# Load order, position of the residual and x requests, and the order of VectorE's and ScalarE's work in a fused 1x1-conv block on one core

## What was changed

W1 is requested ahead of x of image 0, and ScalarE and VectorE take the rows of W1 first and the group norm of image 0 between and behind them. The residual and the next x are requested later in their jobs, behind the broadcasts of the reciprocal deviation. In step 7 of a Strassen job VectorE does the block sum, the operand and the T sum before the square sum, and ScalarE's gelu stands before its square. The SE rows of image b move from steps 5, 6 and 7 to steps 6 and 7. One turn of W2 goes a third of a step on.

```diff
@@ -143,7 +143,7 @@
 
 W2_PIECES = ["W11", "W12", "W22", "S1", "S3", "S2", "S4"]
 W2_TURN = {(0, 7, 1): (0, 1), (1, 1, 0): (2, 3), (1, 3, 2): (4, 5), (1, 4, 1): (6, 7), (1, 5, 1): (8, 9),
-           (1, 6, 1): (10, 11)}
+           (1, 6, 2): (10, 11)}
 W2_TAKE = {(0, 7): (0, 1), (1, 1): (2, 3), (1, 3): (4, 5), (1, 4): (6, 7), (1, 6): (10, 11)}
 W2_MAKE = {(1, 1): (0, 3), (1, 2): (3, 7), (1, 4): (7, 10), (1, 5): (10, 14), (1, 6): (14, 17), (1, 7): (17, 21)}
 W2_STORE = {(1, 2): 3, (1, 3): 7, (1, 5): 10, (1, 6): 14, (1, 7): 17}
@@ -471,8 +471,8 @@
                         sp.wait_ge(z_ready, T * im + r - 3)
                     sp.dma_start(lw_row(im, r), lw_v[:, r, :]).then_inc(lw_loaded[r], 16)
 
+            sp.dma_start(rows(W1_RAW), W1.rearrange("(p t) c -> p t c", p=P)).then_inc(raw_loaded, 16)
             load_x(0)
-            sp.dma_start(rows(W1_RAW), W1.rearrange("(p t) c -> p t c", p=P)).then_inc(raw_loaded, 16)
             load_x(1)
             for j in range(W_SLOTS):
                 store_w1(j)
@@ -515,11 +515,11 @@
                                 load_chunk(i)
                     elif (r, k) in ((4, 1), (5, 6), (5, 7), (5, 8)) and nxt:
                         load_chunk(32 * (q + 1) + {1: 0, 6: 1, 7: 2, 8: 3}[k])
-                    if (r, k) == (3, 2):
+                    if (r, k) == (3, 5):
                         load_residual(2 * q)
-                    if (r, k) == (4, 2):
+                    if (r, k) == (4, 4):
                         load_residual(2 * q + 1)
-                    if (r, k) == (4, 4) and nxt:
+                    if (r, k) == (4, 5) and nxt:
                         load_x(2 * q + 2)
                     if (r, k) == (5, 8) and nxt:
                         load_x(2 * q + 3)
@@ -663,8 +663,6 @@
                             mm.then_inc(p_done, 1)
 
             pe.wait_ge(const_ready, 7)
-            gx_sum(0, 0)
-            gx_sum(0, 1)
             for m in range(2):
                 claim("small", b_read, m + 1)
                 pe.wait_ge(bstep, m + 1)
@@ -675,6 +673,8 @@
                 for o in range(T):
                     mm = nc.tensor.transpose(wt_row(tc)[:, o * P:(o + 1) * P], rows(W1_RAW)[:, o, tc:C:T], ident[:])
                 mm.then_inc(wt_ready, 1)
+            gx_sum(0, 0)
+            gx_sum(0, 1)
             for n in range(JOBS):
                 for k in range(1, steps(n) + 1):
                     step(n, k)
@@ -863,11 +863,12 @@
                             high(1, 0)
                             prep(1, 1)
                         high(n + 1, 1)
-                        square(n, 2)
                         if late:
                             gelu(n - 1, 3)
                         if n == 0:
                             prep(1, 2)
+                        square(n, 2)
+                        if n == 0:
                             prep(1, 3)
                     weights(n, k)
 
@@ -907,15 +908,15 @@
 
             for n, v in enumerate((b1, b2, b3, g1, g2, beta1, beta2, Lb)):
                 act.dma_start(vec[:, n, :], v.rearrange("(p t) -> p t", p=P)).then_inc(vec_loaded, 16)
-            prep(0, 0)
-            high(0, 0)
             for tc in range(HALF + 1):
                 take_row(tc)
             high_w1(0)
             for tc in range(HALF + 1, T):
                 take_row(tc)
+            high_w1(1)
+            prep(0, 0)
+            high(0, 0)
             high(0, 1)
-            high_w1(1)
             for n in range(JOBS):
                 if fast(n):
                     job_fast(n)
@@ -1194,6 +1195,7 @@
             def s_sum1(no, dst, a, b, op):
 
                 wait(dve, s_made, no)
+                dve.wait_ge(wcent_ready, T)
                 if dst == "S4":
                     dve.wait_ge(w1_ready, 3)
                 nc.vector.tensor_tensor(w1_part[dst], w1_part[a], w1_part[b], op).then_inc(s_made, 1)
@@ -1237,31 +1239,31 @@
 
                 n = 0
                 t_sum(n, 2)
-                s_sum1(0, "S1", "W21", "W22", ALU.add)
-                s_sum1(1, "S2", "S1", "W11", ALU.subtract)
+                low_w1(2)
                 low(n, 2)
-                low_w1(2)
+                s_sum1(2, "S3", "W11", "W21", ALU.subtract)
                 t_sum(n, 3)
-                s_sum1(2, "S3", "W11", "W21", ALU.subtract)
+                low_w1(3)
+                low(n, 3)
+                s_sum1(3, "S4", "W12", "S2", ALU.subtract)
                 add(n, 0)
-                low(n, 3)
-                low_w1(3)
-                s_sum1(3, "S4", "W12", "S2", ALU.subtract)
                 low_w1(4)
                 low(n, 4)
                 t_sum(n, 4)
-                for i in range(4):
-                    x_stats_here(1, i)
-                gn_mean_x(1)
+                x_stats_here(1, 0)
                 low(n, 5)
                 low_w1(5)
-                gn_spread(0, 1)
+                x_stats_here(1, 1)
+                x_stats_here(1, 2)
                 low(n, 6)
                 low_w1(6)
+                x_stats_here(1, 3)
+                gn_mean_x(1)
+                add(n, 1)
+                gn_spread(0, 1)
+                square_sum(n, 0)
                 gn_var(0, 1)
-                add(n, 1)
                 gn_shift(1)
-                square_sum(n, 0)
                 add(n, 2)
                 low(1, 0)
                 square_sum(n, 1)
@@ -1318,23 +1320,21 @@
                         if late:
                             normalise(n - 1, 1)
                             normalise(n - 1, 2)
-                        if r == 0:
-                            squeeze(prev, 0, 3)
                     if k == 6:
                         add(n, 1)
                         if late:
                             normalise(n - 1, 3)
                         low(n + 1, 0)
                         if r == 0:
-                            squeeze(prev, 3, 4)
+                            squeeze(prev, 0, 3)
                     if k == 7:
-                        square_sum(n, 1)
                         add(n, 2)
                         low(n + 1, 1)
                         if fast(n + 1):
                             t_sum(n + 1, 1)
+                        square_sum(n, 1)
                         if r == 0:
-                            squeeze(prev, 4, 5)
+                            squeeze(prev, 3, 5)
                     weights(n, k)
 
             def job_plain(n):
@@ -1414,18 +1414,9 @@
                                 x_stats(q, 5)
                                 gn_mean_x(im + 3)
 
-            for i in range(4):
-                x_stats_here(0, i)
-            gn_mean_x(0)
-            gn_spread(0, 0)
-            gn_var(0, 0)
-            gn_shift(0)
-            for i in range(1, 4):
-                prep0(i)
             dve.wait_ge(vec_loaded, 8 * 16)
             for m in range(2):
                 nc.vector.reduce_sum(wmean[:, 8 + m:9 + m], bias[m], AX.X).then_inc(bstep, 1)
-            low(0, 0)
             for m in range(2):
                 mean = wmean[:, 6 + m:7 + m]
                 dve.wait_ge(b_made, m + 1)
@@ -1433,14 +1424,28 @@
                 dve.wait_ge(b_read, m + 1)
                 nc.vector.tensor_scalar(bias[m], bias[m], mean, None, ALU.add).then_inc(bstep, 1)
             centre1(0)
+            x_stats_here(0, 0)
+            centre1(1)
+            centre1(2)
+            x_stats_here(0, 1)
+            centre1(3)
+            low_w1(0)
+            centre1(4)
+            x_stats_here(0, 2)
+            centre1(5)
+            s_sum1(0, "S1", "W21", "W22", ALU.add)
+            x_stats_here(0, 3)
+            gn_mean_x(0)
+            low_w1(1)
+            gn_spread(0, 0)
+            gn_var(0, 0)
+            s_sum1(1, "S2", "S1", "W11", ALU.subtract)
+            gn_shift(0)
+            for i in range(1, 4):
+                prep0(i)
+            low(0, 0)
             t_sum(0, 1)
-            for tc in range(1, HALF):
-                centre1(tc)
-            low_w1(0)
-            for tc in range(HALF, T):
-                centre1(tc)
             low(0, 1)
-            low_w1(1)
             job_first()
             for n in range(1, JOBS):
                 if fast(n):
```

## The program it belongs to

```python
def _L0_conv_ref(x, W1, b1, g1, beta1, W2, b2, g2, beta2, W3, b3):   # layernorm over channels
    h = jnp.transpose(x, (0, 2, 3, 1))
    h = jnp.einsum('bhwc,oc->bhwo', h, W1) + b1
    h = jax.nn.gelu(_layernorm(h, g1, beta1), approximate=False)
    h = jnp.einsum('bhwc,oc->bhwo', h, W2) + b2
    h = jax.nn.gelu(_layernorm(h, g2, beta2), approximate=False)
    h = jnp.einsum('bhwc,oc->bhwo', h, W3) + b3
    return jnp.transpose(h, (0, 3, 1, 2))
def _L1_conv_ref(x, W, b):
    x_se = x.mean(axis=(2, 3))
    x_se = jnp.einsum('bc,oc->bo', x_se, W) + b
    return x * hardsigmoid(x_se)[:, :, None, None]
# _gn: group norm with 32 groups, no affine
x = x + _L0_conv_ref(_gn(x), ...)
x = x + _L1_conv_ref(_gn(x), ...)
```

## The kernel as it stood

| what | value |
|---|---|
| time, median of 3 runs | 2483.26 us (2482.05 to 2484.79) |
| the profiled execution's own time | 2492.29 us |
| its span | 2490.5 us |
| its mean granted TensorE clock | 0.98 |
| TensorE matmul busy | 2318.8 us (93%) |
| VectorE busy | 1893.8 us (76%) |
| ScalarE busy | 1338.7 us (54%) |
| DMA | 557.55 MB, mean 224 GB/s |

### One profiled run, no edit

How to read it: one execution, slowest core, us unless ns; L and a number is a source line. 1 busy time by engine, 2 the same in 40 slices (tenths; PEclk the granted TensorE clock), 3 DMA queues, 4 the chain that set the end, 5 groups by cost and what they waited for, 6 DMA issues and landing times.

```text
span 2490.5 us, 26298 instructions
## 1 busy us (share of the span) xinstructions
PE 2318.8 (93%) x9876; PEld 1835.8 (74%) x9876; DVE 1893.8 (76%) x2272; ACT 1338.7 (54%) x1416; POOL 95.8 (4%) x107
## 2 busy tenths in 40 slices
PE   5889999999999899999999999999999989999995
PEld 4666787777877677776887778777787767777684
DVE  7876777877778777786868868787777777778765
ACT  4665535764367624675346744476535764367621
POOL 0000000000000000000000000000000000000000
PEclk9999999999999999999999999999999999999998
DMA  6678747765567647666486564867747775667543
GB/s 249 233 266 269 246 159 267 235 237 207 202 252 251 217 164 272 237 233 221 156 294 248 200 219 162 320 210 235 248 161 265 223 249 191 213 252 255 194 129 114
DMA packets 175086, 557.55 MB, mean 224 GB/s; under 512 B 32496, under 2 KB 40944, under 8 KB 141680
## 3 DMA queue, kind: packets, MB, share of 16 engines
q1 hardware_dynamic: 149808, 508.65, 58.2%
q10 hardware_dynamic: 25152, 47.21, 5.6%
HBM read 483.94 MB, written 71.74 MB: 223 GB/s over the span
## 4 chain that ended last, share of the span: by engine, by line
issue 46%; PE 30%; DVE 11%; DMA 9%; POOL 2%; ACT 2%; SPq 0%; POOLq 0%; ACTq 0%; DVEq 0%
PE products L657 10%; PE products L659 9%; PE products L660 9%; DMA r_dram<-scal 4%; DMA xs<-in_x 3%; POOL scal L949 2%; DVE grp L1046 2%; DVE a_lo L981 2%; DMA bc<-r_dram 2%; DVE grp L1007 1%; DVE grp L1060 1%; DVE ystat L1069 1%; DVE grp L1016 1%; PE small L571 1%; ACT a_hi L727 1%
## 5 line engine op out<-in xcount | busy, mean ns | idle before, releaser
L657 PE MATMUL products<-a_hi,wr 128*128 128x512 f32 x3168 | 1264.7, 399 | 82.1 <-DVE grp L1016 47.2
L659 PE MATMUL products<-a_hi,wr 128*128 128x512 f32 x3168 | 1245.7, 393 | 0.0
L660 PE MATMUL products<-a_lo,wr 128*128 128x512 f32 x3168 | 1244.3, 393 | 0.0
L657 PEld LDWEIGHTS products<-a_hi,wr 128*128 128x128 f32 x3168 | 602.5, 190 | 279.5 <-issue 145.6
L727 ACT ACTIVATE a_hi<-grp 128x1536 fp32r<-128x1536 f32 x288 | 427.2, 1485 | 564.6 <-PE products L660 347.2
L660 PEld LDWEIGHTS products<-a_lo,wr 128*128 128x128 f32 x3168 | 601.5, 190 | 128.7
L659 PEld LDWEIGHTS products<-a_hi,wr 128*128 128x128 f32 x3168 | 602.6, 190 | 119.6
L981 DVE TENSOR_TENSOR a_lo<-grp,a_hi 128x1536 fp32r<-128x1536 f32 x288 | 504.6, 1752 | 204.4 <-ACT a_hi L727 197.2
L734 ACT ACTIVATE grp<-grp,vec 128x512 f32<-128x512 f32 x384 | 284.2, 804 | 282.8 <-DVE grp L1046 282.8
L1046 DVE TENSOR_TENSOR grp<-grp,bc 128x1536 f32<-128x1536 f32 x128 | 220.9, 1752 | 147.0 <-DMA bc<-r_dram 147.0
L717 ACT ACTIVATE sq<-grp 128x1536 f32<-128x1536 f32 x128 | 190.0, 1484 | 167.2 <-DVE grp L1016 141.2
(11 more groups left out here) (99 smaller groups left out, 542.0 us busy)
## 6 DMA issues: line engine op xcount, KB each, us to landing
wr<-w_dram SPq DMA_DIRECT2D x249, 1152.0 KB, 8.1
grp<-in_x SPq DMA_DIRECT2D x64, 768.0 KB, 8.7
grp<-in_x SPq DMA_DIRECT2D x32, 1536.0 KB, 10.6
out<-grp ACTq DMA_DIRECT2D x60, 768.0 KB, 6.8
xs<-in_x SPq DMA_DIRECT2D x42, 512.0 KB, 8.7
bc<-r_dram SPq DMA_DIRECT2D x64, 256.0 KB, 5.1
xs<-in_L_conv_W SPq DMA_DIRECT2D x35, 384.0 KB, 14.4
sq<-in_L_conv_W SPq DMA_DIRECT2D x32, 384.0 KB, 3.9
```

The costliest lines, as they stand in the source:

```text
L657: nc.tensor.matmul(acc, hi, a_hi[:, a, c, :], start=(fresh and c == 0), stop=False, skip_group_check=True)
L659: nc.tensor.matmul(acc, lo, a_hi[:, a, c, :], start=False, stop=False, skip_group_check=True)
L660: mm = nc.tensor.matmul(acc, hi, a_lo[:, a, c, :], start=False, stop=(c == HALF - 1), skip_group_check=True)
```

## Expected

TensorE, busy for 93% of the span, was taken to bound the kernel. Residual 40 us, SE rows 45 less some 10, block sums and gelu 8, start a wash: about 83 us, giving 2400 us, 8 in 10 between 2370 and 2440.

## Timing with the edit

New time over old: 0.9747, so faster.

The changed kernel takes 2421.28 us (median of 4 runs, 2417.31 to 2423.69) against 2483.95 us beside it: a ratio of 0.9747, 95% interval 0.973 to 0.9764, which is 62.7 us faster. The forecast was 2400 us, with a range of 2370 to 2440 us.

The account below looks back on a forecast made before the run.

Parts of the forecast that it names:

- The residual: Fourth job of a pair: moved behind the broadcasts, TensorE's waits for copies and block sum go; 40 us in 8 pairs.
- The SE rows: One step later, the block sum no longer stands behind VectorE's wait for broadcast means; 45 us in 7 pairs, less some 10.
- half clock: TensorE after a long wait: about 13 matmuls run 0.43 and not 0.23 us apart, the 1.2 GHz level, 2.6 us.
- Block sums and gelu first: Block sums and gelu ahead of the square sums: about 1 us a pair, 8 us.
- The start: A wash: first product perhaps 3 us later as x comes later, while three weight waits of 4 us in job 0 go.
- The way to a slower kernel: Late square sum delays ScalarE's square and next layer-norm sum; 3 us and half clock at two boundaries a pair, 90 us: 2490 us.

## Review

### Why the prediction was right in sign and range, and 21 us too fast

**The main cause.** The kernel became 62.7 us faster (2483.95 to 2421.28 us) chiefly because the residual load no longer stands ahead of a tiny store in the DMA queue. With that one request alone moved, from behind step 2 to behind step 5 of the fourth job, the kernel took 2432.8 us, ratio 0.978 (0.9765 to 0.9794): 55 us by the ratio. Moving the residual of image b and the next x as well left it at 2433.3 us. The Strassen jobs' normalising needs a reciprocal deviation that goes to DRAM and comes back; in the second pair the store of 2 KB landed 12.1 us after its request, and 3.0 us after it once the 3 MB were behind it. The request of the broadcast came 11.7 to 13.2 us after that of the store in the 8 pairs, and 3.7 to 5.0 us with that one request moved.

**The residual: mechanism right, size short.** The forecast put it at 2.0 us of waits for the copies, 1.9 us for the block sum and 1.2 us of half clock in each of 8 pairs, 40 us; all three requests together measured 52.4 us, by the interval 49 to 56 us. TensorE's timeline before has, over 8 pairs, 18.4 us of waits for the copies ahead of step 6, and for the block sum 17.0 us ahead of step 7 and 1.0 us in the step behind it: 36.4 us or 4.6 a pair and not 3.9. The half clock behind them was undersized too: 62 matmuls of the trace before run 0.43 and not 0.23 us apart there, 12.4 us in all, 1.55 us a pair and not 1.2. Together 48.8 us. A wait also costs more than the idle time that is listed: counted from the start of one matmul to the start of the next, a wait listed as 2.00 us costs 2.27 us, and the 20 waits here cost some 5 us more than listed. That makes 54 us.

**The SE rows: right mechanism, half clock overcharged.** The forecast was a gross 45 us less 10, 35 us; with the SE rows alone moved the kernel took 2463.0 us, ratio 0.9909, 22.6 us (19 to 26). The wait itself was sized well: 4.57, 3.59, 2.71, 4.56, 2.47, 4.59 and 2.77 us make 25.3, against 3.8 x 7. The forecast then charged 13 matmuls at half clock to each of the seven waits, 18 us, from one instance; counted in the trace they are 6, 12, 7, 7 and 6 behind five of the waits and none behind two, 38 matmuls or 7.6 us. The 8.0 us that come back as a wait of the layer-norm sum had been foreseen as 10. 25.3 + 7.6 - 8.0 is 24.9 us.

**Block sums and gelu first: 8 us forecast, nothing measured.** With this order alone the kernel took 2487.5 us, ratio 1.0007 (0.9997 to 1.0018). The block sum waits 6.3 us less and the copies and layer-norm sum 4.1 us more: the wait was moved to steps that are about as tight. Besides, the profiled execution had 24 more matmuls at half clock, 4.8 us, which is more than the 2.2 us of waits that went.

**The start: the step that failed.** The forecast called it a wash: the first product 3 us later, and 4 us of waits in job 0 gone. In fact it costs 10 to 11 us: with the whole start of before put back the changed kernel took 2411.1 and not 2421.3 us. The first product comes at 44.28 and not 33.29 us. Half of that, 5.7 of 11.0 us, is one wait that was not looked up: VectorE's new first instruction needs the eight bias and gain vectors, which land at 15.56 us, while W1 is there at 9.64. With the bias work behind the statistics the first product came at 38.60 us and the kernel took 2415.7 us. Before the change VectorE had the statistics of x to do in that time, from 5.75 us on. The other half fits VectorE's work on W1, which now stands ahead of the end of the group norm (its aggregate comes at 34.30 and not at 14.95 us), but no run took that work away, so this half is not shown. Nor did job 0's waits go. Of the three of 1.64, 2.02 and 0.75 us only the second was for a weight; it is gone, but in their place stand 2.18 us for the block sum, 3.00 us for the copies and 1.36 us for the statistics of x. TensorE meanwhile sits idle between the turns of W1 and the group sums, and the granted clock is 0.50 from 34 to 44.2 us.

**The sum.** By the ratios the requests give 52.4 us, the SE rows 22.6, the order of step 7 minus 1.7: 73.3 us. The three together, without the start, measured 74.3 us (2411.1 us), so they add up; less 11.4 us for the start that is 62.9 us, the measured 62.7. Each ratio is good to 3 or 4 us, so the sum closes better than it had to. Beside the forecast the residual gave 12 us more and the SE rows 12 us less: two errors that cancel by luck. The miss of 21 us is therefore the size of the other two, 10 us for the order of step 7 and 11 us for the start.

**The way to a slower kernel did not open.** It was feared that the square sum behind the block sum, operand and T sum would delay ScalarE's square and the next layer-norm sum by 3 us at two boundaries of each pair. The layer-norm sum's wait did grow from 19.5 to 33.2 us, but after the first pair the longest is 2.65 us. After 380 us one matmul runs at half clock, where before there were 93. ScalarE does the gelu ahead of the square, and the T sum, which waited 5.9 us in 14 times for the gelu before, does not wait for ScalarE in these places now. No run kept the old order of ScalarE alone, so how much that part helped is not shown.

### What to carry to other kernels

When a small transfer lies on a round trip that compute waits for, look at what its queue requested in the microseconds ahead of it, and put the large loads that have slack behind it. Ask first whether anything waits for that round trip: the store of the fifth job came back nearly 5 us sooner too, and it was worth nothing. Before work is moved to the front of a start, look up when each of its inputs lands, small vectors too. Price the half clock from all its instances in the trace, not from one.

### What the runs showed of the hardware

- The half clock after a wait varied and did not follow its length. In the kernel before, 12, 8, 7 and 5 matmuls ran 0.43 us apart behind four waits of 2.93 or 2.94 us, each of which came 9 us behind a wait for the copies. Behind one of 3.59 us it was 12, behind three of 4.56 to 4.59 us 6 or 7, behind waits of 2.47 to 2.77 us 7 or none, and behind two of 2.13 and 2.19 us 8. The Trainium skill, TensorE: Matmul & The Clock Gate, section Wait — 56ns, not 53.3ns?, states 426.7 ns from start to start for 512 columns cold and 215.7 ns warm; the trace agrees on the first with 0.43 us, and at full clock it shows 0.227 us for these float32r products, 5% more than the page's figure; here the measured one holds.
- The vectors of 3 KB, requested by ScalarE from 0.79 us on, took a median of 9.3 to 9.8 us to land with the 2.3 MB of W1 requested at the same time, and 6.1 to 6.6 us with blocks of x of 768 KB first. The Trainium skill, DMA: Bandwidth & Descriptors, section Issuing engines are not separate DMA queues, says that transfers of all issuing engines share the same 16 DMA engines and interleave; the trace agrees.
- The 768 KB loads of x took a median of 12.8 us after the change and 8.7 before. That comes from where they are requested, directly behind the residual of image b: with all three requests moved in the kernel before it was 11.7 us, and with the residual of image a alone moved 8.8 us. It cost nothing, since these two kernels took the same time.
